# Convolution kernel and four batches' routing moved into the attention layer's last body, with a loop-free stage behind it

## Chip, cores and metric

One core of a Trainium2 chip runs the whole program as one launch. The metric is device time in microseconds, lower is better; every time below is of this one core.

## What is computed

Two transformer-like layers over x of shape (16, 512, 128), 16 batches b of 512 tokens (four tiles of 128 tokens each) and 128 channels. In the second layer the attention is a long convolution whose kernel is made by Fourier transform, and the feed-forward part is a mixture of 8 experts with the top 2 by a router. Cut from the reference:

```python
xn = layernorm(x); s = attn0(xn); g = silu(ffn0(xn)); x = x + s * g      # layer 0: softmax, 16 heads
xn = layernorm(x)
AB = rfft(pad(ab)); K = AB[128:] / AB[:128] + h_0[:, None]               # convolution kernel k: 64 taps each
k = irfft(K, n=1024)[:, :512]
y = irfft(rfft(k.T, n=1024) * rfft(xn, n=1024, axis=1))[:, :512]         # s of layer 1
router_logits = einsum('bth,eh->bte', xn, router_w); top 2, softmax over the two
h1 = gelu(einsum('bth,efh->btef', xn, w1) + b1); out = h1 @ w2 + b2, of the two experts, weighted
x = x + y * silu(mixed_output)
```

## The kernel before

There are four parts, each behind a barrier for all engines: `layer0`, `route_and_convolve`, `experts` and `combine`. All data are float32.

**`layer0`** goes through 16 bodies, one for each batch, of 16 steps. Body 0 and bodies 13 to 15 are written out, the others are a loop (`bodies`, L200). In a step TensorE makes the scores of one group of four heads and one tile of keys for ScalarE's four exponentials (L599), the scores for the row maxima of a later step, and the product of the previous step's probabilities with v (L714). One piece of "side" work goes with each step, by the list SIDE: projections, the gate's matrices, transposes of x, always for a following batch; "max1" (transposes of the row maxima, step 5) is the batch's own, "proj" (step 9) the output projection of the batch before. In the last body, batch 15's, 14 of 16 steps have no side work, and TensorE runs a filler product there (`keep_awake`). SyncE's queue in a body is: q and k of the next batch (two DMAs of 1 MB), the second half of the previous batch's y and its denominators (`move_y`), its inverses (`spread_inverses`), the row maxima of the second half (`place_maxima`), the first half of y, and later the q and k parts. GpSimd's order in a body is: y of the batch before times its inverses (L382), its gate (three operations, L387 to L391), its normalisation (L351 to L358), with splits and products for later batches between. The second layer norm's output `res.xn` of a batch is finished one body later, that of batch 15 behind the last body, in a chain of single operations of ScalarE, SyncE, VectorE, GpSimd and TensorE.

**`route_and_convolve`** (L885) does two things. *Routing*, for each batch: fetch of its normalised x to a fixed tile (L1057), four transposes (L1120), copy (L1070), scores against 8 experts (L1127), choice of the top two on VectorE (`choose`, from L1246), rank of every token within its expert by matmuls with a triangular matrix (L1135 to L1139), place on VectorE (`place_tokens`, to L1286), copy of rows (L1065), and on GpSimd eight indirect DMAs of 128 rows each (L1378) that put the rows, sorted by expert, into memory. *Convolution*: the kernel k is made first (spectrum L1166, division L1304 to L1319 on VectorE, inverse transform L1180, all on the way to a store to memory), then for each quad of four channels SyncE loads a Toeplitz matrix of 1 MB (`toep`, two buffers), VectorE picks the quad's columns of x out of `res.xn` (L1211), TensorE multiplies (L1150, 16 instructions), ScalarE copies reversed (L1079), TensorE turns (four transposes, L1158), VectorE writes the four copies and three sums (L1218, L1222).

Batches 0 and 1 are routed around the making of k, 2 to 5 in a loop without convolution, and 6 to 15 with three quads each. TensorE's order in such a body is:

```python
product(q, p)
turn(q - 2, p)
turn_x(b, par)
product(q + 1, 1 - p)
turn(q - 1, 1 - p)
score(b, par)
product(q + 2, p)
turn(q, p)
rank_tokens(b)
```

GpSimd's trains 0 and 1 are written out, 2 to 15 are in a loop. Rows have two buffer sets. After the last train come fill rows and the experts' counts; `experts` reads the sorted rows.

## Time and profile before

| | |
|---|---|
| median of three runs | 1584.65 us (1583.71 to 1589.16) |
| the profiled execution's own time | 1584.49 us |
| its span in the profile | 1582.7 us, mean granted clock 0.921 |
| TensorE, VectorE, ScalarE, GpSimd busy | 81%, 65%, 55%, 35% |

The span is what the profiler sees from the first to the last instruction; 1.8 us of the time lie around it. Granted clock is TensorE's, 1.00 being 2.4 GHz and 0.50 being 1.2 GHz. A row's bracket tells how long its engine was idle before and which instruction released it. "PEld" is TensorE's loading of the stationary operand.

### The profile page before, as it was taken

The numbers are of one execution on the slowest core, as the hardware profiler recorded it, in microseconds if no ns is written. First come the engines' busy times: TensorE is split into PE (matmuls) and PEld (weight loads), VectorE is DVE, ScalarE is ACT, GpSimd is POOL, SyncE is SP. The second block draws the span as 40 slices with busy tenths as digits, with TensorE's granted clock in tenths as the row PEclk, the third lists the DMA queues.
The fourth block names the chain that finished last, engine by engine and source line by source line (L and its number), as shares of the span: only waits on it lengthen the run. The fifth ranks groups of instructions, "written<-read, shape, count | busy, mean of one in ns | idle before, by whom it ended". The sixth has DMA issues, their size and how long they took to land. (4 is left out here: it accounts for less than half of the span.)

```text
span 1582.7 us, 30204 instructions
## 1 busy us (share of the span) xinstructions
PE 1280.8 (81%) x8112; PEld 662.8 (42%) x8112; DVE 1030.0 (65%) x2496; ACT 870.5 (55%) x1682; POOL 553.7 (35%) x543
## 2 busy tenths in 40 slices
PE   5889999999999999999899993426566399999980
PEld 2423433343333333333333332213233287888770
DVE  1878888888888888888778811524454254454447
ACT  0277777777777777777777771212222244444432
POOL 2122342333234333323322222562545344444440
PEclk9999999999999999999999995657877599999995
DMA  6322212231221132122303001337767222222229
GB/s 225 107 79 101 103 53 70 103 106 50 69 103 66 56 107 102 53 70 99 103 20 107 11 13 65 116 148 241 235 216 222 62 66 62 66 64 65 61 59 318
DMA packets 109858, 160.12 MB, mean 101 GB/s; under 512 B 17489, under 2 KB 47761, under 8 KB 109394
## 3 DMA queue, kind: packets, MB, share of 16 engines
q1 hardware_dynamic: 100242, 141.14, 27.6%
q0 software_dynamic: 8448, 17.58, 3.2%
q10 hardware_dynamic: 1088, 0.54, 0.1%
q8 instruction: 25, 0.41, 0.1%
q14 instruction: 55, 0.45, 0.1%
HBM read 104.20 MB, written 49.77 MB: 97 GB/s over the span
## 5 line engine op out<-in xcount | busy, mean ns | idle before, releaser
L447 DVE TENSOR_REDUCE row_max<-ps_max 128x2 f32<-128x1024 f32 x512 | 620.1, 1220 | 146.1 <-PE ps_max L632 144.7
L599 ACT ACTIVATE probs<-ps_exp 128x512 f32<-128x512 f32 x1024 | 559.2, 602 | 209.0 <-PE ps_exp L632 205.1
L632 PE MATMUL ps_exp<-q_op,k_op 32*128 32x512 f32 x1024 | 317.2, 496 | 3.8 <-ACT probs L599 3.5
L632 PEld LDWEIGHTS ps_exp<-q_op,k_op 32*128 32x128 f32 x1024 | 138.8, 181 | 352.7 <-ACT probs L599 308.8
L714 PE MATMUL ps_y<-probs,v_aug 128*32 128x512 f32 x2048 | 274.6, 606 | 5.1 <-issue 4.8
L632 PE MATMUL ps_max<-k_op,q_op 32*128 32x512 f32 x1024 | 253.6, 495 | 2.1 <-DMA k_op<-k_parts_scratch 1.0
L1482 ACT ACTIVATE hidden<-ps_h,b 128x256 f32<-128x256 f32 x268 | 118.5, 473 | 161.2 <-PE ps_h L1459 154.2
L1525 POOL DMA_INDIRECT y_scratch<-result,goes_to x134 | 128.4, 958 | 157.4 <-DVE result L1510 142.8
L1378 POOL DMA_INDIRECT sorted_scratch<-rows,place x128 | 123.3, 963 | 146.9 <-DVE place L1286 106.1
L351 POOL TENSOR_TENSOR rstd<-var_eps,minus_half 128x4 f32<-128x4 f32 x32 | 32.4, 1013 | 316.7 <-DVE var_eps L442 316.7
L1466 PE MATMUL ps_o<-w,hidden 128*128 128x128 f32 x1072 | 131.7, 276 | 0.0
L1459 PE MATMUL ps_h<-unit_xT,w 128*128 128x256 f32 x536 | 128.8, 384 | 2.4 <-DVE tails L1499 2.4
L1466 PEld LDWEIGHTS ps_o<-w,hidden 128*128 128x128 f32 x1072 | 125.3, 192 | 0.0
L375 POOL TENSOR_TENSOR hT<-silu_g,up 128x512 f32<-128x512 f32 x48 | 61.0, 1272 | 146.1 <-ACT up L579 146.1
L1459 PEld LDWEIGHTS ps_h<-unit_xT,w 128*128 128x128 f32 x536 | 97.8, 193 | 13.8 <-issue 3.0
L632 PEld LDWEIGHTS ps_max<-k_op,q_op 32*128 32x128 f32 x1024 | 94.8, 181 | 10.7 <-DVE row_max L447 5.4
L1150 PE MATMUL ps_conv<-toep,conv_in 128*32 128x256 f32 (+1 forms) x512 | 66.4, 650 | 32.9 <-DMA toep<-k_pad_scratch 13.7
L1508 DVE CAST goes_to<-tails 128x1 uint32 x134 | 20.6, 154 | 99.6 <-DMA y_scratch<-result,goes_to 84.0
L632 PE MATMUL ps_side<-xnT,wu 128*128 128x512 f32 x96 | 53.7, 641 | 34.8 <-DVE silu_g L465 34.8
L714 PEld LDWEIGHTS ps_y<-probs,v_aug 128*32 128x32 f32 x2048 | 40.5, 108 | 69.6 <-issue 67.2
L1079 ACT ACTIVATE by_time<-ps_conv 128x512 f32<-128x512 f32 x32 | 19.1, 596 | 89.2 <-PE ps_conv L1158 45.0
L632 PE MATMUL ps_side<-xnT,wg 128*128 128x512 f32 x96 | 53.7, 641 | 7.0 <-ACT v_aug L575 7.0
(160 smaller groups left out, 1454.7 us busy)
## 6 DMA issues: line engine op xcount, KB each, us to landing
toep<-k_pad_scratch SPq DMA_DIRECT2D x32, 1024.0 KB
q_op<-q_parts_scratch SPq DMA_DIRECT2D x16, 1024.0 KB, 5.6
k_op<-k_parts_scratch SPq DMA_DIRECT2D x16, 1024.0 KB, 8.5
unit_rows<-sorted_scratch SPq DMA_DIRECT2D x136, 66.0 KB
q_parts_scratch<-q_hi SPq DMA_DIRECT2D x16, 512.0 KB, 3.1
k_parts_scratch<-k_hi SPq DMA_DIRECT2D x16, 512.0 KB, 2.8
q_parts_scratch<-q_lo SPq DMA_DIRECT2D x16, 256.0 KB, 2.4
k_parts_scratch<-k_lo SPq DMA_DIRECT2D x16, 256.0 KB, 2.1
```

Source lines behind the costliest of these rows:

```text
L351: pool.tensor_tensor(rstd[k][:, :, 0], var_eps[k][:, :], minus_half[:, :], ALU.pow).then_inc(rstd_ready[k], 1)
L375: pool.tensor_tensor(hT[:, f, :], silu_g[f % 2][:, :], up[f % 2][:, :], ALU.mult).then_inc(h_ready, 1)
L447: dve.tensor_reduce(row_max[group // 2][:, t, head:head + 2], ps_max[u][:, :, :], AX.X, ALU.max)\
L599: act.activation(probs[s % 2][:, i, :], ps_exp[i % 2][:, :], ACT.Exp).then_inc(exp_done, 1)
L632: return pe.matmul(out, lhsT, rhs, start=True, stop=True)
L714: last = pe.matmul(ps_y[rows(i), :], frame, probs[s % 2][:, i, :], start=(s % HALF == 0), stop=(s % HALF == HALF - 1))
L1150: last = pe.matmul(ps_t[p][32 * i:32 * i + 32, 0:T - 256 * u], inputs[p][:, u, i, :, :].rearrange("p h b -> p (h b)"), toep[p][:, i, 256 * ...
L1378: pool.indirect_dma_start(dram["sorted"], bass.IndirectOffsetOnAxis(place[k][p][:, t:t + 1], 0), rows[k][p][:, t, :], None)\
L1459: pe.matmul(ps_h[f][:, 0:UNIT], w1[:, e, 128 * f:128 * f + 128], xT[:, :], start=True, stop=True).then_inc(h_scores, 1)
L1466: last = pe.matmul(ps_o[i][:, 0:C], hidden[:, f, 128 * i:128 * i + 128], w2[:, e, f, :], start=(f == 0), stop=(f == FE - 1))
L1482: act.activation(hidden[:, f, :], ps_h[f][:, 0:UNIT], ACT.Gelu, bias=b1[:, e, f:f + 1]).then_inc(h_ready, 1)
L1525: pool.indirect_dma_start(dram["y"], bass.IndirectOffsetOnAxis(goes_to[i][:, 0:1], 0), result[i][:, :], None)\
```

## The change

In the last body of `layer0` the fillers give way to the making of k and the routing of batches 0 to 3; the division lies in pieces over VectorE's steps 5 to 14. GpSimd issues the trains of batches 0 to 2 there and three DMAs of batch 3's. SyncE loads the inverse transform's tables and copies rows by DMA. The rest of the inverse comes behind the last step, and ScalarE stores k and loads the first two matrices. In the stage behind, nothing loops; batches 4 to 15 have 32 quads between them (2.67 each), the Toeplitz matrices have four buffers (in the storage of q and k's operands), the product reads its weights straight out of `res.xn`, the transposes too, and rows have three buffer sets. The diff's core:

```diff
+ROUTED = 4
+ROW_SETS = 3
+TOEPS = 4
 # layer0, SyncE
+                    for part in range(2):
+                        sp.dma_start(inv[part], dram["inv"][:, part, :, :]).then_inc(inv_loaded, 16)
+                    sp.dma_start(nyq_row, dram["nyq"]).then_inc(inv_loaded, 16)
+                    for n in range(ROW_SETS - 1):
+                        sp.wait_ge(xn_ready[1], n + 1)
+                        route.copy_rows(sp, res, n)
                 if not is_first(b):
                     move_y(b - 1, 1)
                     spread_inverses(b - 1)
...
 # layer0, GpSimd
+                if not exists(b + 1):
+                    route.scatter(pool, dram, 0)
                 if not is_first(b):
                     gate_out(b - 1, 1 - par, side_of(b, "proj") + 1)
...
+                    route.scatter(pool, dram, 1)
                 if not is_first(b):
                     normalise(b - 1, b - 1, 1)
+                if not exists(b + 1):
+                    route.scatter(pool, dram, 2)
...
             normalise_y(B - 1)
+            route.scatter(pool, dram, 3, range(0, 3))
             gate_out(B - 1, (B - 1) % 2, side(B - 1, STEPS) + 1)
 # layer0, VectorE, step s of the last body (divide(s) holds the division's pieces)
+                        n, then = divmod(s - 6, 2)
+                        if 0 <= n < ROUTED:
+                            if then:
+                                route.place_tokens(dve, banks, n)
+                            else:
+                                route.choose(dve, banks, n)
+                        divide(s)
 # layer0, ScalarE
+                        if 0 < s <= FT:
+                            act.wait_ge(spec_made, s)
+                            act.activation(spec[:, s - 1, ...], ps_side[:, :], ACT.Copy).then_inc(spec_copied, 1)
...
+            act.dma_start(dram["k_pad"][:, 0:T], kernel_rows[:, :]).then_inc(k_stored, 16)
+            act.wait_ge(k_stored, 32)
+            for q in range(2):
+                load_toep(act, dram, route, ops, q)
             from_side("proj", B - 1, (B - 1) % 2, side(B - 1, STEPS))
 # layer0, TensorE, in place of the filler
+            def instead_of_side(s):
+                if s < FT:
+                    spectrum(s)
+                if s == 4:
+                    last_frequency()
+                n, then = divmod(s - 4, 2)
+                if s >= 4 and not then:
+                    if n < ROUTED:
+                        pe.wait_ge(xn_ready[1], n + 1)
+                        route.turn_x(pe, res, banks, n)
+                    if 0 <= n - 1 < ROUTED:
+                        route.rank_tokens(pe, banks, n - 1)
+                if s >= 5 and then and n < ROUTED:
+                    route.score(pe, banks, n)
+                if s in (7, 11, 13, 14):
+                    wait(pe, side_free, side(B - 1, s))
+                    keep_awake()
+                if s == STEPS - 1:
+                    back(0)
+                    back(1)
 # behind the last body
+            for n in range(2, 2 * FT):
+                back(n)
+            last_back()
 # route_and_convolve
+            for q in range(2, NQ):
+                wait(sp, convolved, q + 1 - TOEPS)
+                load_toep(sp, dram, route, ops, q)
+                if q == TOEPS - 1:
+                    weights.load(sp, dram)
...
+                for u in range(2):
+                    for i in range(CG):
+                        last = pe.matmul(ps_t[p][32 * i:32 * i + 32, 0:T - 128 * u], res.xn[:, u::2, CG * q + i], toep_of(ops, q)[:, i, 128 * u:],
+                                         start=(u == 0), stop=(u == 1))
...
+            for b in batches:                       # TensorE; convolve(q) is product(q), turn(q - 1)
+                qs = quads(b)
+                route.turn_x(pe, res, banks, b)
+                convolve(qs[0])
+                route.score(pe, banks, b)
+                convolve(qs[1])
+                route.rank_tokens(pe, banks, b)
+                for q in qs[2:]:
+                    convolve(q)
...
+            for b in batches:                       # ScalarE
+                route.copy_x(act, banks, b)
+                reverse(qs[0])
+                reverse(qs[1])
+                route.exp(act, b)
+                for q in qs[2:]:
+                    reverse(q)
+                route.fetch_rows(act, res, b)
...
+            for b in batches:                       # VectorE
+                out(qs[0] - 1)
+                route.choose(dve, banks, b)
+                out(qs[0])
+                route.place_tokens(dve, banks, b)
+                for q in qs[1:-1]:
+                    out(q)
...
+            route.scatter(pool, dram, ROUTED - 1, range(3, SCATTERS))      # GpSimd
+            for b in batches:
+                route.scatter(pool, dram, b)
```

The sum out of PSUM has four copies and two additions, whose halves lie interleaved. The row maxima's buffer is one instead of two, and `combine` keeps the second experts' rows in the matrices' storage.

## Rows read from the trace of the kernel before

**Rows 1.** Stretches of the span, busy time of each engine in them; granted clock, DMA share, GB/s

```profile
916.00:951.00 35.00, 34.53 (x170) 11.71 (x169) 1.42 (x9) 25.32 (x48) 8.16 (x7) 1.00 0.04 14
...
974.30:1056.70 82.40, 38.28 (x192) 25.95 (x192) 37.42 (x219) 16.61 (x32) 38.99 (x41) 0.56 0.39 145
...
1086.70:1234.70 148.00, 93.11 (x777) 49.18 (x766) 75.52 (x573) 36.07 (x71) 68.92 (x72) 0.78 0.68 211
```

**Rows 2.** Timeline of the stage's front: start, duration, engine, line, idle before and releaser

```profile
977.72 1.87 PE L1127 MATMUL ps_s<-rw,xnT_now 128*128 128x8 f32 x8 [0.69 <-ACT xnT_now L1070]
979.52 7.19 PE L1166 MATMUL ps_conv<-taps,fwd 64*128 64x256 f32 x16
...
990.00 0.41 DVE L1305 TENSOR_SCALAR s_all<-s_all 128x512 f32<-128x512 f32 x1
...
1004.64 9.60 PE L1180 MATMUL ps_nyq<-s_all,ratio 128*128 128x512 f32 x16
```

**Rows 3.** Timeline, GpSimd's trains of indirect DMAs and the first load behind them

```profile
1023.04 0.96 POOL L1378 DMA_INDIRECT sorted_scratch<-rows,place  x1 [6.45 <-DVE place L1286]
...
1034.73 0.96 POOL L1378 DMA_INDIRECT sorted_scratch<-rows,place  x1 [1.91 <-issue]
...
1138.23 0.96 POOL L1378 DMA_INDIRECT sorted_scratch<-rows,place  x1 [6.64 <-DVE place L1286]
...
1154.68 0.96 POOL L1378 DMA_INDIRECT sorted_scratch<-rows,place  x1 [6.65 <-DVE place L1286]
...
1243.58 0.96 POOL L1378 DMA_INDIRECT sorted_scratch<-rows,place  x1 [0.30 <-issue]
...
1253.12 0.94 SPq L1436 DMA_DIRECT2D unit_rows<-sorted_scratch  x2
```

**Rows 4.** Timeline, results of TensorE inside the trains of 1023.04 and 1138.23 and who takes them

```profile
1023.48 1.87 PE L1127 MATMUL ps_s<-rw,xnT_now 128*128 128x8 f32 x8 [0.69 <-ACT xnT_now L1070]
...
1025.39 0.19 DVE L1246 COPY logits<-ps_s 128x32 f32<-128x32 f32 x1 [3.16 <-PE ps_s L1127]
...
1028.07 0.25 PE L1139 MATMUL ps_rank<-hot_both,before 128*128 128x8 bf16 x4
...
1028.95 1.11 PE L1120 MATMUL ps_x<-ident,xn_now 128*128 128x128 f32 x4 [0.63 <-issue]
...
1032.75 0.17 DVE L1276 TENSOR_TENSOR taken<-ps_rank,taken 128x8 f32<-128x8 f32 x1 [4.09 <-remote]
...
1034.19 0.60 ACT L1070 ACTIVATE xnT_now<-ps_x 128x512 f32<-128x512 f32 x1 [5.29 <-remote]
...
1141.40 0.96 PE L1127 MATMUL ps_s<-rw,xnT_now 128*128 128x8 f32 x8
...
1143.39 1.50 PE L1150 MATMUL ps_conv<-toep,conv_in 128*32 128x512 f32 x16 [1.03 <-DMA toep<-k_pad_scratch]
...
1148.22 0.19 DVE L1246 COPY logits<-ps_s 128x32 f32<-128x32 f32 x1 [3.04 <-remote]
```

**Rows 5.** Groups by line in 1050 to 1260: busy, mean ns, idle before and releasers

```profile
L1218 DVE COPY s_all<-ps_conv 128x64 f32 (+1 forms) x128 | 19.7, 216 | 19.7 <-PE ps_conv L1158 9.8 <-remote 8.0 <-issue 1.8
...
L1211 DVE COPY conv_in<-xn_all 128x64 f32 (+1 forms) x128 | 18.6, 234 | 41.1 <-PE ps_conv L1150 19.4 <-remote 18.0 <-issue 3.8
L1150 PEld LDWEIGHTS ps_conv<-toep,conv_in 128*32 128x32 f32 x512 | 17.4, 132 | 66.2 <-issue 52.5 <-DVE conv_in L1211 9.8 <-DMA toep<-k_pad_scratch 3.3
```

**Rows 6.** Timeline of the last body: a filler of TensorE, and the chain behind the last step

```profile
927.25 0.91 PE L632 MATMUL ps_side<-wu,wg 128*128 128x384 f32 x2
...
951.32 0.60 ACT L605 ACTIVATE y_raw<-ps_y 128x512 f32<-128x512 f32 x1 [1.19 <-PE ps_y L714]
...
961.33 1.26 POOL L382 TENSOR_TENSOR yT<-y_rows,inverse 128x512 f32<-128x512 f32 x1 [18.82 <-DMA inverse<-scratch_inverses]
...
965.50 1.26 POOL L387 TENSOR_TENSOR s_out<-s_out,bp_row 128x512 f32<-128x512 f32 x1 [2.90 <-ACT s_out L570]
```

**Rows 7.** One stretch, same columns as rows 1: weights, matrices and a train at once

```profile
1023.04:1034.73 11.69, 3.52 (x26) 2.94 (x26) 3.62 (x31) 2.70 (x6) 7.65 (x8) 0.50 1.05 425
```

More of the change, by code:

```diff
@@ L774, in one @@
                         what = SIDE[s]
+                        if what == "max1" and not exists(b + 1):
+                            pe.wait_ge(spec_copied, FT)
                         if what == "max1" and is_first(b):
@@ L1157, in turn @@
                 for t in range(TT):
-                    last = pe.transpose(ps_b[p][:, t, :, :].rearrange("p c b -> p (c b)"), by_time[p][:, 128 * t:128 * t + 128], res.ident[:, :])
+                    last = pe.transpose(ps_b[q % 2][:, t, :, :, :].rearrange("p c b h -> p (c b h)"), by_time[q % 2][:, 128 * t:128 * t + 128], res.ident[:, :])
                 last.then_inc(time_turned, 1)
-            pe.wait_ge(early.loaded, early.LOADS)
-            turn_x(0, 0)
-            score(0, 0)
-            for f in range(FT):
-                for part in range(2):
-                    pe.matmul(ps_spec[:, f, part, :], fwd[:, part, 128 * f:128 * f + 128], taps[:, :], start=True, stop=True)
@@ L1167, in _ @@
-            pe.matmul(ps_nyq[0:1, 0:2 * C], fwd[:, 0, L // 2:L // 2 + 1], taps[:, :], start=True, stop=True).then_inc(transformed, 1)
-            rank_tokens(0)
-            def route(b, par):
-                turn_x(b, par)
-                score(b, par)
-                rank_tokens(b)
-            route(1, 1)
-            pe.wait_ge(inv_loaded, 32)
-            pe.wait_ge(divided, 1)
-            for f in range(FT):
-                for part in range(2):
-                    pe.matmul(ps_k[:, :], ratio[:, part, f, :], inv[:, part, f, :], start=(f == 0 and part == 0), stop=False)
@@ L1181, in _ @@
-            pe.matmul(ps_k[:, :], nyq_ratio[0:1, :], nyq_row[0:1, :], start=False, stop=True).then_inc(inverted, 1)
-            only_route(pe, route)
-            product(0, 0)
-            product(1, 1)
-            def one(b, q, par, p):
-                product(q, p)
-                turn(q - 2, p)
-                turn_x(b, par)
-                product(q + 1, 1 - p)
-                turn(q - 1, 1 - p)
-                score(b, par)
-                product(q + 2, p)
-                turn(q, p)
-                rank_tokens(b)
@@ L1197, in _, with convolve @@
-            bodies(pe, one)
-            turn(NQ - 2, 0)
-            turn(NQ - 1, 1)
+            def convolve(q):
+                product(q)
+                if q:
+                    turn(q - 1)
+            for b in batches:
+                qs = quads(b)
+                route.turn_x(pe, res, banks, b)
[5 more added lines that the diff above has]
+                    convolve(q)
@@ L1200, in _ @@
+            turn(NQ - 1)
             load_ends(pe)
@@ L1203, in _, with out @@
         def _(dve):
-            xn = res.xn[:, :, :].rearrange("p (b t) c -> p t b c", b=B)
             s_out = s_all[:, :, :].rearrange("p (b t) c -> p t b c", b=B)
-            def pick(q, p):
-                wait(dve, convolved, q - 1)
-                for t in range(TT):
-                    last = dve.tensor_copy(inputs[p][:, t // 2, :, t % 2, :].rearrange("p c b -> p b c"), xn[:, t, :, at(q)])
-                last.then_inc(picked_in, 1)
-            def out(q, p):
+            def out(q):
+                if q < 0:
+                    return
+                at = slice(CG * q, CG * q + CG)
+                halves = [ps_b[q % 2][:, :, :, :, h].rearrange("p t c b -> p t b c") for h in range(2)]
@@ L1223, in out @@
+                last.then_inc(whole_out, 1)
+                dve.wait_ge(whole_out, q + 1)
+                for t in range(2, TT):
+                    last = dve.tensor_tensor(s_out[:, t, :, at], halves[1][:, t - 2, :, :], s_out[:, t, :, at], ALU.add)
                 last.then_inc(spread, 1)
-            for k in range(2):
-                for p in range(2):
-                    last = dve.memset(rows[k][p][:, :, C:], 0.0)
-            last.then_inc(cleared, 1)
+            route.clear(dve, [ROW_SETS - 1])
@@ L1347, in _ @@
-            bodies(dve, one)
+            dve.tensor_copy(fill_rows[:, :, C], route.fill_numbers).then_inc(fill_step, 1)
+            for b in batches:
+                qs = quads(b)
+                out(qs[0] - 1)
[4 more added lines that the diff above has]
+                    out(q)
             def done(ins, n):
```

728 lines of the change are left out of this document (363 added, 365 removed).

## The prediction

> **What bounds the kernel now.** I read the busy time by stage first [rows 1]. The attention layer's last body ends at about 951 us and is TensorE's: 34.53 of 35 us busy. Then comes the chain of batch 15's y, projection, gate and normalisation, one instruction after the other, to 974.3, then the routing and convolution stage to 1234.7, where TensorE is 38.28 of 82.4 us busy in the front and 93.11 of 148.0 behind it, and no other engine nor the DMA (share 0.68) is full. So this stage waits on order, not on work. Its front is a chain [rows 2]: transpose of x, score, the spectrum (7.19 us at the low clock), on VectorE the division from 990.0 and one batch's choice (some 12 and 2.5 us), at 1004.64 the inverse transform (9.60 us), and only then a first convolution matrix.
>
> Behind it, GpSimd's queue sets the beat [rows 3]: each batch has a train of eight indirect DMAs at 0.96 us and 0.30 us between them, 9.79 us in all. While batches are only routed, the next train comes 1.9 us after the last ends (beat 11.7 us); where three channel quads go with each batch it comes 6.65 us later (beat 16.45 us; 148.0 us for nine trains). 1253.12 us, 8.6 us after the last train's end (1243.58 + 0.96), is where the experts' first load goes.
>
> Why 6.65 us? The late results tell [rows 4]. The score matmuls of one batch are over at 1142.36 us, inside the train of 1138.23. VectorE, idle, takes them only at 1148.22, when that train is over, and the profile names a remote releaser. The rank matmuls that start at 1028.07 last 0.25 us and are taken at 1032.75; the transposes of 1028.95 to 1030.06 at 1034.19. TensorE's results reach the waiters 4 to 6 us late in the later part of a train; those of a train's first three microseconds come on time (score over at 1025.35, taken 1025.39). So a beat holds: train, then whatever of score, choice, rank and place has not been passed by then.
>
> **The last body.** Per matmul kind, I price at full clock, taking half of the cold rows as TensorE's granted clock in this body is 1.00 against 0.56 in the stage [rows 1, 2]. Spectrum: 7.19/2 = 3.6, last frequency 0.5, four transposes of x at 1.11/2 [rows 4], with their waits 0.65 each: 2.6, four scores 4.2 (1.87/2 and a little), four ranks 2.0, two terms of the inverse 1.2: 14.1 us. Ten of fourteen fillers go; one lasts 0.91 us [rows 6] and some 0.84 stand beside nothing: -8.4. Net +5.7; ScalarE's added copies (four spectra, four of x) make some steps its own: +1, so +6.7 us. VectorE's part (division 12 us, choices and places 4 x 3.8, row maxima beside) goes on idle time, as 1.42 of 35 us are busy [rows 1]: 0, and up to +5 if one step's pieces outlast the step. SP's two 1 MB loads and four row copies stand ahead of the move of y and the denominators; y of batch 14 has slack, since in the ordinary bodies two 1 MB loads of q and k stand in the same place: 0, up to +5, which would hold the row maxima of batch 15's second half, as SP moves those behind the inverses.
>
> GpSimd: train 0 can start when batch 0 is placed, at step 7 of 16, some 925 us by steps of 3.1 us (16 from 900.5 to 950), and stands ahead of batch 14's gate: that gate, the statistics that VectorE makes of it and VectorE's pieces queued behind them come 2 to 3 us later, on idle time. Trains 1 and 2 stand around its normalisation, and all are done near 964 us, before the last y can come (958 + 10): 0. Three scatters of batch 3 (3.8 us) then stand ahead of the last gate, where 2.9 us were idle (962.59 to 965.50, [rows 6]): +1.3 us with the issue around it. The rest of the inverse (fourteen matmul passes, some 6.5 us) lies in the y chain's 10 us after the last evacuation (951.32 to 961.33); the kernel's store and two loads stand ahead of ScalarE's last evacuation with 1.6 us to spare: 0, up to +3.
>
> Late results have a price here too, as the exponentials wait on TensorE: two trains lie in the body, at some 4 us each [rows 4], +8 us (between 0, if they stay on time, and +11 by the 5.29 us row with ScalarE's two buffers gone). The third lies in the y chain behind GpSimd itself. Sum: the stage behind starts 6.7 + 1.3 + 8 = 16 us later, at 974.8 + 16 = 990.8.
>
> **The stage.** Gone: spectrum, division, inverse, four batches' trains (two unrolled, two of the beat 11.7), picks (four of 234 ns a quad, three quads a beat, [rows 5]), fetches of x for the transpose. Added: one sum reads its halves out of PSUM interleaved; the copies go four at 216 ns with two sums instead of three [rows 5]; VectorE had 75.5 of 148 us of work [rows 1] and loses the picks, so it bounds nothing. The product streams 512 and 384 columns instead of 512 and 256, +17% of 1.50 us [rows 4]: 1.75, and 2.8 at the low clock for the first. Transposes, score, two products: first train at 14 us after the start (1.1 transposes + 0.7 copy + 2.8 cold product + 1.9 score + 2.5 choice + 4 product and turn + 1 rank and place), beside five scatters left of batch 3: 1004.8 us.
>
> Then eleven beats. Order in each: transpose of x, one product and turn, score, another, rank, two times in three a third product. In before's beat the score stood behind two products and two turns; now one. When a train ends at E, its held results come out: rank to place 1.3 us, next train at E + 2. TensorE meanwhile makes a product and turn (2.2 us) and the score: E + 3.4, 1.4 us inside the new train, where results come on time. Then choice (2.5 us, E + 6), with the second product beside it, and the rank at some E + 6.5, 4.5 us inside the train: held until that train ends. So the beat of the routing-only batches, 9.8 + 2 = 11.8, should hold itself. Against that: 2.67 quads at 2.2 us and 1.6 us of routing are 7.5 us, in a window of 5.5 us before results are held; one turn spills (0.66). I take 12.5. Bounds: 10.8 us without late results (2.67 matrices of 1.05 MB and eight scatters of 128 rows x 528 bytes are 3.34 MB; 211 GB/s at a share of 0.68 [rows 1] is 310 at a full one; GpSimd's own train with its start is 10.1), and 9.8 + 6.65 - 0.6 (a pick) = 15.8 if the score stays late [rows 3, 5]. Weights (4.7 MB) and two more matrices at the start take about 16 us at 425 GB/s [rows 7], beside the first two batches, which have four matrices: 0.
>
> Last train starts 1004.8 + 11 x 12.5 = 1142.3, ends 1152.1, first expert load 8.6 later: 1160.7 against 1253.1 [rows 3], -92.4. Against the profiled execution's 1584.49 us (span 1582.7 and 1.8 around it; the median is 1584.65): **1492**. The rest is untouched.
>
> **The strided weights.** The product's 32 stationary columns are now read straight from the normalised x, a column every 1 KB, where the picks laid them side by side. The trace has no such load: contiguous ones are 132 ns [rows 5]. VectorE's copies out of PSUM step 64 bytes and take 216 ns for 64 elements against 190 for 32 contiguous, so a step as such costs it nothing seen. I take 0, between 0 and several tenths of a microsecond a load. The Trainium skill's page SBUF — State Buffer, section "Door 1: The DMA port swizzle", says that each access that crosses to a new 16-byte line pays a penalty, and for fp32 that is every column here; it speaks against this step, and by it the beat would be TensorE's. No run here shows the size yet.
>
> **The rivals.** (a) *Nothing is late* when the loops are gone (0.22): the body shift is 8, first train 12.5 behind 982.8, eleven beats of 10.8, then 18.4: 1132.5, so 1464 us. For: trains 0 and 1, outside GpSimd's loop, show no late result. Against: they had none due in their middle. (b) *The score stays late* (0.24): a load or a turn makes it miss the first 3 us; 1004.8 + 11 x 15.8 + 18.4 = 1197, so 1528. For: seven of nine beats of before. (c) *The gain is half eaten* (0.08): the body stretches 20 to 40 us by choices behind row maxima and trains, or loads hold the products at a beat of 15 to 18: 1540 to 1580. (d) *Slower by the strided loads* (0.04): 32 products have from 1000 to 1258 us, so 8.0 us each; less turn and routing 1.4 and the stream of 1.75 leaves 4.9 us over sixteen loads, 0.30 above the 132 ns. From 0.43 us a load the kernel is slower; at 0.6 it would be some 1670 us. For it: the address step; against: nothing in the rows costs by its step. That the change doesn't do what it says can't be told from (b) or (c) by time alone, and is in them.
>
> **How the numbers follow.** My case has 0.42, with 1481 to 1509 by a beat of 11.5 to 14. The likeliest is 1492. The range to 8 in 10 takes (a) in with its lower edge and (b) with the body's unknown +8: 1456 to 1538. About 0.3% is what a measurement of this kernel tells from no change. Faster by more: 0.42 + 0.22 + 0.24 + 0.07 = 0.95; same 0.01; slower 0.04.
>
> **What would show it.** Trains every 12.5 us, next one about 2 us after the last ends, VectorE's wait for ranks (not for scores) on a remote releaser; score taken within 3 us of a train's start. The body some 15 us longer, with two gaps of 4 us on ScalarE. Weight loads of the product at 0.13 us. Wrong if the beat is over 14 or under 11, if idle time stands on the matrices' loads, or if the body grows by over 25 us.

## The result and the profile after

| | before | changed |
|---|---|---|
| median of 8 runs each | 1586.50 us (1583.71 to 1589.16) | 1533.67 us (1527.68 to 1537.60) |
| ratio to before | 1 | 0.9663 [0.9646, 0.9681] |
| profiled execution (span) | 1584.49 us (1582.7) | 1532.44 us (1530.6) |
| last body, first to last exponential | 49.0 us | 69.7 us |
| last normalisation's end | 974.3 us | 1009.7 us |
| last train's start | 1234.7 us | 1181.25 us |
| experts' first matmul | 1255.7 us | 1209.15 us |

The kernel is faster by 52.8 us, 3.4%. The forecast was 92 us (1492 us), and the time lies inside the range, near its upper end. The stretches of the changed kernel, with the columns of [rows 1]:

```profile
904.00:954.00 50.00, 48.06 (x286) 23.13 (x282) 33.80 (x135) 32.16 (x65) 17.18 (x17) 0.82 0.36 111
954.00:986.00 32.00, 27.47 (x93) 8.47 (x92) 9.38 (x38) 9.37 (x18) 16.14 (x16) 0.70 0.11 35
986.00:1009.70 23.70, 2.05 (x8) 1.78 (x8) 1.42 (x9) 0.60 (x1) 11.04 (x10) 0.52 0.42 121
...
1072.50:1181.30 108.80, 87.36 (x623) 44.60 (x623) 49.15 (x377) 24.93 (x52) 61.56 (x65) 0.89 0.64 213
```

The body's last 20 us and the inverse transform behind it (954 to 986) have TensorE busy for 27.47 of 32 us at a granted clock of 0.70: it is at 1.2 instead of 2.4 GHz up to 956.3 us and from 959.7 to 976.8. In the first stretch the clock is 1.00 up to 935.8 us and 0.5 behind it. The steady part of the stage (1072.5 to 1181.3) has eight trains, 13.6 us each in the mean (seven beats of 13.3 to 13.5 and one of 14.9), and no engine is full: DMA 0.64, TensorE 80%.

The beat, from the timeline of the changed kernel, 1141 to 1155 us:

```profile
1141.06 0.96 POOL L315 DMA_INDIRECT sorted_scratch<-rows,place  x1 [3.46 <-ACT rows L229]
...
1141.33 0.97 PEld L197 LDWEIGHTS ps_s<-rw,xnT_now 128*128 128x128 f32 x8 [1.01 <-ACT xnT_now L218]
...
1142.42 0.19 DVE L259 COPY logits<-ps_s 128x32 f32<-128x32 f32 x1 [0.83 <-PE ps_s L197]
...
1144.86 0.24 PE L210 MATMUL ps_rank<-hot_both,before 128*128 128x8 bf16 x4
...
1152.45 0.17 DVE L290 TENSOR_TENSOR taken<-ps_rank,taken 128x8 f32<-128x8 f32 x1 [5.50 <-remote]
1152.51 0.60 ACT L218 ACTIVATE xnT_now<-ps_x 128x512 f32<-128x512 f32 x1 [6.02 <-remote]
...
1154.40 0.95 POOL L315 DMA_INDIRECT sorted_scratch<-rows,place  x1 [3.48 <-DVE place L300]
```

The score of 1141.33 is over and taken within 1.4 us of the train's start, as the forecast had it. The rank matmuls of 1144.86 last 0.24 us; VectorE, waiting, takes them at 1152.45, 7.3 us late, behind the train's end (1150.92) by 1.5 us. ScalarE's copy of the next transposes comes with it. Then place and 3.5 us of GpSimd's idle time in all. [rows 4] show the same for the kernel before.

ScalarE's two longest waits for the exponentials' scores in the last body, and TensorE at the end of the first:

```profile
938.38 1.09 ACT L983 ACTIVATE probs<-ps_exp 128x512 f32<-128x512 f32 x2 [0.54 <-PE ps_exp L1033]
...
941.55 0.79 PE L1033 MATMUL ps_exp<-q_op,k_op 32*128 32x512 f32 x2
...
943.79 1.08 ACT L983 ACTIVATE probs<-ps_exp 128x512 f32<-128x512 f32 x2 [4.32 <-PE ps_exp L1033]
...
944.44 1.28 PE L1033 MATMUL ps_exp<-q_op,k_op 32*128 32x512 f32 x2 [0.23 <-ACT probs L983]
...
961.54 1.08 ACT L983 ACTIVATE probs<-ps_exp 128x512 f32<-128x512 f32 x2 [3.49 <-remote]
```

The first row's pair is followed by 4.32 us of nothing on ScalarE: train 0 runs from 931.76 to 942.16. But only the end of this wait is a late result. The scores that it waits for end at 942.34 and are told some 1.4 us later; before them TensorE makes the output projection and the router's scores at 1.2 GHz, and it is idle for 0.23 us in all. The 3.49 us ahead of 961.54 lie behind train 1 (950.05 to 960.13): these scores end at 958.60 and are told 2.9 us late, and TensorE is idle for 2.6 us. In the second profile of the same kernel ("changed, again" below) the two are told 3.2 and 2.8 us late.

The chain behind the last body, where [rows 6] have 10.0 us from the last copy of y to GpSimd's product:

```profile
973.17 2.08 PE L1140 MATMUL ps_max<-q_op,tanh_g 128*128 128x512 f32 x2
...
976.85 1.06 PE L1115 MATMUL ps_y<-probs,v_aug 128*32 128x512 f32 x8
...
977.99 0.60 ACT L989 ACTIVATE y_raw<-ps_y 128x512 f32<-128x512 f32 x1 [3.62 <-PE ps_y L1115]
...
980.49 0.53 SPq L588 DMA_DIRECT2D dens<-scratch_dens  x1
...
984.35 0.16 DVE L930 TENSOR_TENSOR xnT<-ps_max,h 128x1 f32<-128x1 f32 x1 [15.45 <-PE ps_max L1143]
...
985.03 0.54 DVE L801 RECIPROCAL inverses<-dens 128x64 f32<-128x64 f32 x1
...
987.26 0.37 ACTq L93 DMA_DIRECT2D q_op<-k_pad_scratch  x1
987.57 0.61 SPq L598 DMA_DIRECT2D inverse<-scratch_inverses  x1
...
995.91 1.26 POOL L701 TENSOR_TENSOR yT<-y_rows,inverse 128x512 f32<-128x512 f32 x1 [15.98 <-DMA inverse<-scratch_inverses]
```

Here it takes 17.9 us. (The copy itself comes 3.6 us behind the last exponential's end where it was 1.2: the first two terms of the inverse, 973.17 to 976.9 at the low clock, stand ahead of TensorE's last product with v, which itself lasts 1.06 us as before.) The denominators' load was issued at 980.49, but VectorE's reciprocal comes at 985.03, behind the kernel rows, which it takes first and which wait for the inverse transform. Then the spread of the inverses, issued at 987.57, runs together with two 1 MB matrices issued at 987.26 and 987.66, and lands 8.3 us later; in the kernel before it took 3.3 us (958.05 to 961.33).

The stage's end, against the last row of [rows 3]:

```profile
1190.09 0.95 POOL L315 DMA_INDIRECT sorted_scratch<-rows,place  x1 [0.30 <-issue]
...
1206.45 0.95 SPq L1507 DMA_DIRECT2D unit_rows<-sorted_scratch  x2
1206.60 1.17 POOL L1590 DMA_DIRECT2D result<-const_ident  x2 [15.55 <-POOLq L1276]
```

From the last indirect DMA's end to the experts' first load it is 15.4 us where it was 8.6: GpSimd's wait in its sequencer is 15.55 us, against 8.73 before. The instruction in it is the drain at the stage's end, 8.31 us in the changed kernel and 1.37 before.

### The profile page after: what moved, and what is told of

The parts are those of the page before. It is cut to its first block and busy times, and to the rows that moved or that the text cites. A ratio compares the mean times of both kernels' runs of the same rounds, so it can differ in the third digit from the quotient of the medians.

```text
span 1530.6 us, 29388 instructions
## 1 busy us (share of the span) xinstructions
PE 1286.0 (84%) x8092; PEld 663.9 (43%) x8092; DVE 1010.0 (66%) x2343; ACT 855.9 (56%) x1661; POOL 555.1 (36%) x543
## 5 line engine op out<-in xcount | busy, mean ns | idle before, releaser
L1115 PE MATMUL ps_y<-probs,v_aug 128*32 128x512 f32 x2048 | 280.0, 617 | 5.1 <-issue 5.1
L1553 ACT ACTIVATE hidden<-ps_h,b 128x256 f32<-128x256 f32 x268 | 118.7, 473 | 155.6 <-PE ps_h L1530 137.7
L315 POOL DMA_INDIRECT sorted_scratch<-rows,place x120 | 116.2, 968 | 96.9 <-issue 31.7
L1530 PEld LDWEIGHTS ps_h<-unit_xT,w 128*128 128x128 f32 x536 | 97.8, 193 | 13.8 <-issue 3.1
L1344 ACT ACTIVATE by_time<-ps_t 128x512 f32<-128x512 f32 x32 | 19.1, 598 | 115.4 <-remote 65.0
L1523 PE MATMUL ps_unit_x<-ident,unit_rows 128*128 128x128 f32 x136 | 29.5, 299 | 36.5 <-DMA unit_rows<-sorted_scratch 32.2
```

Of the source, the lines that this page charges most:

```text
L315: pool.indirect_dma_start(dram["sorted"], bass.IndirectOffsetOnAxis(self.place[k][p][:, t:t + 1], 0), self.rows[k][p][:, t, :], None)\
L1115: last = pe.matmul(ps_y[rows(i), :], frame, probs[s % 2][:, i, :], start=(s % HALF == 0), stop=(s % HALF == HALF - 1))
L1523: last = pe.transpose(ps_x[:, 128 * i:128 * i + 128], rows[i][:, 0:C], res.ident[:, :])
L1530: pe.matmul(ps_h[f][:, 0:UNIT], w1[:, e, 128 * f:128 * f + 128], xT[:, :], start=True, stop=True).then_inc(h_scores, 1)
L1553: act.activation(hidden[:, f, :], ps_h[f][:, 0:UNIT], ACT.Gelu, bias=b1[:, e, f:f + 1]).then_inc(h_ready, 1)
```

## The experiments

Each kernel is compared with the kernel before on its own chip (medians there 1594.56, 1588.77 and 1584.62 us). The experts' part behind its first matmul, the same code in all, took 320 to 327 us by execution, so a stage's gain is read at the experts' first matmul, and the ratio beside it. The changed kernel's own two profiles differ there by 3.3 us (1209.15 and 1205.8), so smaller differences at this point say nothing.

| | ratio to before | last body, us | experts' first matmul, us |
|---|---|---|---|
| changed, again | 0.9677 [0.9648, 0.9705] | 69.7 | 1205.8 |
| trains in fours | 0.9635 [0.9580, 0.9689] | 63.9 | 1204.1 |
| trains in twos | 0.9898 [0.9836, 0.9960] | 62.2 | 1253.2 |
| order of the tail | 0.9598 [0.9554, 0.9643] | 70.0 | 1203.4 |
| trains behind the body | 0.9686 [0.9624, 0.9748] | 57.6 | 1216.0 |
| weights late | 0.9627 [0.9601, 0.9653] | 69.2 | 1199.9 |
| train 3 not split | 0.9656 [0.9615, 0.9697] | 69.7 | 1209.5 |
| more fillers | 0.9679 [0.9648, 0.9709] | 68.6 | 1205.3 |
| score early | 0.9711 [0.9660, 0.9762] | 69.2 | 1198.6 |
| three combined | 0.9603 [0.9576, 0.9629] | 69.3 | 1191.9 |
| combined, body paced | 0.9564 [0.9534, 0.9595] | 65.5 | 1204.1 |
| two matrix buffers | 0.9762 [0.9732, 0.9791] | 69.2 | 1218.9 |

### What holds TensorE's results: trains in fours and in twos

```diff
         for n in which:
             k, t = divmod(n, TT)
+            if n and n % 4 == 0:       # 2 in the second kernel
+                pool.wait_ge(self.scattered[p], 16 * (SCATTERS * (b // ROW_SETS) + n))
             pool.indirect_dma_start(...)
```

> Each train of eight indirect DMAs waits, before its fifth, until the first four have landed. Theory A (TensorE's results are held while indirect DMAs are outstanding, and come out when these have drained): a train grows from 9.8 to some 12 to 14 us, but results come out at its middle, some 6 us behind its start, the rank among them, so the next train follows within 0.5 us of the last one's end: beat 12.5 to 14 us against 13.4, time within 1% of the changed kernel; the last body's steps 9, 11 and 12 shrink from 7.6, 6.6 and 6.8 us to 5 or less. Theory B (they are held for the whole of GpSimd's train, whatever is outstanding): the next train still comes 3.5 us behind the end, beat 16 to 17.5 us, time 30 to 45 us longer than the changed kernel.

> Each train waits after every two indirect DMAs until they have landed. Theory A: no result of TensorE is more than 3 us late, the exponentials of the last body wait on it for 1 to 2 us at a time at most, so the last body is 8 to 12 us shorter than in the changed kernel unless its clock stays at 0.5; the train grows to 16 to 22 us and then is the beat itself: 11 beats x 3 to 8 us, 30 to 90 us longer than the changed kernel. Theory B: beat is train plus 3.5 us, 20 to 25 us, and results stay late until each train ends.

In fours, a train takes 11 to 15 us, but the next often follows 0.3 to 1.7 us behind it, the mean beat is 14.1 us against 14.0 to 14.1 in the changed kernel's two profiles (theory B's 16 to 17.5 is out), and the body is 5.8 us shorter. In twos, the beat is 18.2 us, the train itself, and the kernel loses 44 us against the changed one, but the holds are gone. I compared the semaphore updates by TensorE's instructions with those instructions' modelled ends, from 1060 to 1240 us: in the changed kernel 47 updates come over 0.4 us late, 4.1 us in the mean and 7.7 at most; in twos 6 do, 1.4 us at most. In fours 50 do, 3.3 us in the mean and 10.0 at most, so in this stage they don't bring the results out at a train's middle: one train's second half and the next one's first often follow each other after 0.3 us. In the body (931 to 982 us) the changed kernel has 11 late updates, up to 4.1 us; fours have 4, at most 1.3 us, twos one of 0.7 us, and the kernel without trains there none. So the hold depends on how closely the indirect DMAs follow each other without a wait for their landing, not on GpSimd's having a train in hand as such: theory A. Whether their number or their traffic does it, these runs don't separate. The body in twos, same columns as [rows 1]:

```profile
931.00:939.00 8.00, 7.22 (x66) 4.11 (x58) 5.69 (x35) 5.37 (x12) 4.04 (x4) 1.00 0.35 106
939.00:947.00 8.00, 7.09 (x60) 3.44 (x52) 5.76 (x28) 5.21 (x12) 5.03 (x5) 1.00 0.19 58
947.00:955.00 8.00, 3.22 (x30) 1.30 (x26) 7.21 (x33) 2.46 (x6) 5.80 (x6) 0.83 0.28 82
955.00:968.00 13.00, 13.00 (x51) 3.64 (x43) 5.18 (x22) 5.91 (x12) 8.55 (x10) 0.71 0.10 32
```

The clock stays at 1.00 through the whole of train 0 (931.0 to 945.8) and into train 1, and falls only in TensorE's pause of 948.2 to 953.0 (3.22 of 8 us busy in the third row). That pause is not a hold:

```profile
945.24 2.02 DVE L293 TENSOR_TENSOR picked<-hot,rank 128x32 f32<-128x32 f32 x2
...
949.06 1.75 DVE L834 TENSOR_TENSOR up<-v_aug 128x512 f32<-128x512 f32 x1
...
952.76 0.19 DVE L273 TENSOR_TENSOR hot_both<-hot 128x32 bf16<-128x32 f32 x1
...
953.01 0.22 PE L206 MATMUL ps_max<-hot_both,before 128*128 128x8 bf16 x2 [4.78 <-issue]
```

The ranks of batch 3 wait for VectorE's choice, and VectorE is late with it: it has the places of batch 2 and pieces of the division in its queue, and while GpSimd runs the gate (945.80 to 950.26) two products that took 0.29 us elsewhere take 2.02, and one of 0.69 us takes 1.75.

### What the trains cost the body: trains behind it, and more fillers

```diff
-ROUTED = 4
+ROUTED = 3
-                    route.scatter(pool, dram, 0)      # and 1, 2, in the last body
...
             normalise(B - 1, B - 1, 1)
+            route.scatter(pool, dram, 2)              # 0 and 1 first in the next stage
```

> Three batches are routed in the last body instead of four, and none of the trains is issued there: batch 2's comes behind the last normalisation, those of 0 and 1 at the next stage's start. Theory A (trains stall the body and, with the stall, TensorE's clock falls to 0.5): no step of the last body is over 4.5 us, the granted clock stays at 1.0 in it, and from its first to its last exponential it takes 54 to 57 us instead of 70. Theory B (the added work with its small matmuls lowers the clock, whatever the trains do): clock of 0.5 in steps 8 to 14 again and 64 us or more. The total says little: three trains that lay beside the body are now on the path, 1530 to 1555 us.

Without trains the body takes 57.6 us, yet one step has 6.2 us, and the granted clock falls all the same, for 13.7 us:

```profile
930.00:938.00 8.00, 7.22 (x52) 4.32 (x44) 5.69 (x35) 5.09 (x11) 0.00 (x0) 0.76 0.28 81
938.00:946.00 8.00, 7.78 (x42) 2.98 (x41) 5.26 (x25) 3.84 (x8) 4.01 (x3) 0.50 0.05 14
946.00:954.00 8.00, 7.57 (x35) 2.51 (x31) 7.72 (x27) 5.11 (x10) 2.21 (x2) 0.88 0.00 0
```

Both theories hold in part. TensorE was 0.78 us without work for VectorE's choice (up to 932.68), then had ranks of 8 columns, a wide product and the projection, and the clock fell at 934.2. The changed kernel's first fall is the same one and not the hold's: it comes at 935.8 us (938.3 in its second profile), behind the same pause of 0.78 us, and ahead of the first long hold (from 942.34). Trains in fours have it too, at 938.0, with no update over 1.3 us late. In twos it doesn't come, though the pause is there as well; what tips it stays open. The changed kernel's second fall, at 959.7, comes 0.1 us after TensorE began the pause that train 1 makes (0.3 us in its second profile), so that the hold brings it about is not shown either.

Of the body's 20.7 us, 8.6 are left without trains (with one batch's routing less, some 2 us by my estimate), and 10 to 12 go with the trains, holds and low clock together. Fours, with the same four batches and hardly a hold, take back 5.8 of them.

```diff
-                if s in (7, 11, 13, 14):
+                if s in (6, 7, 8, 10, 11, 12, 13, 14):
```

> In the last body TensorE's filler runs in steps 6, 8, 10 and 12 as well. Theory A (TensorE's clock falls in steps 8 to 14 because of its pauses and thin small matmuls, and 40 us at 0.5 cost more than the trains' holds): the granted clock stays at 1.0 at least until the first hold is over or longer, steps 9 to 14 take 4 to 6 us, body 5 to 12 us shorter in spite of four fillers of 0.5 to 0.9 us. Theory B (the holds bring the clock down whatever TensorE does between them): the clock falls at 936 us again and the body is 2 to 5 us longer.

The clock fell at 943.9 instead of 935.8 us, in the first hold (TensorE idle from 941.5 to 944.6), and again at 964.4; the body took 68.6 us. The fillers put off the first fall by 6 to 8 us, pay for themselves and no more (the ratio is the changed kernel's), and here the clock falls in a hold: theory B in that, though later.

### The tail

```diff
             bodies(one)
+            invert(B - 1)
             dve.wait_ge(inverted, 1)
             dve.tensor_tensor(kernel_rows[:, T - 1:T], ...)
             dve.tensor_copy(kernel_rows[:, 0:T - 1], ps_k[:, 0:T - 1]).then_inc(k_ready, 1)
-            invert(B - 1)
 # ScalarE
+            from_side("proj", B - 1, (B - 1) % 2, side(B - 1, STEPS))
             act.wait_ge(k_stored, 32)
             for q in range(2):
                 load_toep(act, dram, route, ops, q)
-            from_side("proj", B - 1, (B - 1) % 2, side(B - 1, STEPS))
```

> Behind the last body VectorE inverts batch 15's denominators before it takes the kernel rows, and ScalarE loads the first two matrices after its last evacuation instead of before. Theory A (the tail's 8 us more than before are VectorE's order, 4 us, and the inverse's spread standing behind 2 MB of matrices, 5 us): from the last evacuation of y to the next of GpSimd's operations on y 17.9 us shrink to 9 to 11 us; total 7 to 9 us less than the changed kernel, 1524 to 1527 us. Theory B (GpSimd's third train holds the results that the chain needs): 15 us or more stay, total within 3 us of the changed kernel.

From the last copy of y (978.9) to the product (989.18) it is now 10.3 us, the reciprocal at 983.17, and the spread lands 3.7 us after its issue at 985.49. So the tail's 8 us were order (2.7 us from the denominators' load to the reciprocal) and collision (4.6 us in the spread), theory A; one kernel has both edits, and these rows tell them apart. The last normalisation ends at 1003.0 instead of 1009.7 us. The total is 1529.38 us, 4.3 us below the changed kernel's on another chip and not the 7 to 9 expected; by the ratios (0.9598 against 0.9663 and 0.9677) it would be 10 to 12 us, and their intervals just miss each other. Which of the two sizes holds is not settled.

### The weights, and the split train

```diff
-                if q == TOEPS - 1:
+                if q == 15:
                     weights.load(sp, dram)
```

> The experts' weights (4.7 MB) are loaded behind matrix 15 instead of behind matrix 3. Theory A (the first two beats of the stage, 18.5 and 15.0 us, are long because matrix 4 and 5 stand behind the weights on SyncE's queue): both come to 13.5 us, some 6 us less in all, if the weights then find idle DMA time; 1526 to 1529 us. Theory B (they are long for another reason, TensorE's low clock at the stage's start): 18 and 15 us stay, total within 2 us of the changed kernel or a little longer.

In the changed kernel TensorE's only long wait for a matrix makes the first beat 18.5 us:

```profile
1038.70 3.17 PE L1368 MATMUL ps_t<-q_op,xn_all 128*32 128x512 f32 x16 [9.73 <-DMA q_op<-k_pad_scratch]
```

With the weights late the first beats are 13.4 us each, as theory A has it, 6.7 us less in all. Two later ones, from 1087.95 and 1130.24 us, are 15 us where the changed kernel has one such; the weights, issued at 1065 to 1068 us, are not beside them, and what makes them longer stays open. The stage from its first own train to its last is 151.1 us instead of 155.6: the gain is 4.5 us, not 6.

```diff
-            route.scatter(pool, dram, 3, range(0, 3))
...
-            route.scatter(pool, dram, ROUTED - 1, range(3, SCATTERS))
+            route.scatter(pool, dram, ROUTED - 1)
```

> Batch 3's train is issued whole in the stage behind; no three scatters stand ahead of the last gate. The gate can start 0.6 to 1.3 us earlier, as 2.9 of the 3.8 us are a wait for ScalarE's evacuation anyway. The second question is the stage's end: GpSimd's drain there took 8.31 us in the changed kernel and 1.37 before. Theory A (the drain depends on how the 128 indirect DMAs are divided between the two stages, 27 and 101): with 24 and 104 it takes another time, 1 to 8 us. Theory B (it depends on the loop-free code of the stage): 8.3 us again. Total 1525 to 1533 us.

From the product of y to the last normalisation's end 13.0 us instead of 13.8; nothing in the total. The drain took 8.55 us, and that at the end of the attention layer 2.96 instead of 3.21. Over the kernels it was 1.37 us with 0 and 128 indirect DMAs in the two stages, 1.35 with 8 and 120, 8.55 with 24 and 104, 8.31 with 27 and 101 (in all eleven profiles with this division). Theory B falls, as trains behind the body have the loop-free stage and 1.35 us; the division has a part in it, by what rule stays open.

### The beat: score early

```diff
-                convolve(qs[0])
                 route.score(pe, banks, b)
-                convolve(qs[1])
+                convolve(qs[0])
                 route.rank_tokens(pe, banks, b)
-                for q in qs[2:]:
+                for q in qs[1:]:
                     convolve(q)
```

> In the stage behind, TensorE scores a batch right after its transposes and ranks it after one product and turn, instead of two; ScalarE and VectorE follow that order. Theory A (the beat of 13.4 us is the train of 9.8, the hold of the rank's result until 1.5 us behind the train and 2 us of placing): the rank now comes within the first 3 us of a train, before results are held, so its place is there when the train ends; beat 10.5 to 12 us, total 15 to 30 us less than the changed kernel. Theory B (with 2.67 quads a beat TensorE's and the loads' work bounds it near 13 us): beat 13 us or more, total within 5 us.

(ScalarE's and VectorE's orders are changed to match, and ScalarE copies the rows earlier.) The usual beat stays 13.4 us, against my theory A, and for a reason that the timeline of 1116 to 1130 us shows:

```profile
1116.55 0.47 PEld L187 LDWEIGHTS ps_x<-ident,xn_all 128*128 128x128 f32 x4
...
1119.04 0.21 DVE L259 COPY logits<-ps_s 128x32 f32<-128x32 f32 x1 [1.18 <-PE ps_s L197]
...
1121.58 0.24 PE L210 MATMUL ps_rank<-hot_both,before 128*128 128x8 bf16 x4
...
1123.61 0.60 ACT L1344 ACTIVATE by_time<-ps_t 128x512 f32<-128x512 f32 x1 [5.72 <-remote]
...
1128.00 0.17 DVE L290 TENSOR_TENSOR taken<-ps_rank,taken 128x8 f32<-128x8 f32 x1 [1.25 <-remote]
...
1129.97 0.96 POOL L315 DMA_INDIRECT sorted_scratch<-rows,place  x1 [3.63 <-DVE place L300]
```

Everything moved later by one product: transposes of x start after the train does, not before, the rank is done 5.3 us inside the train, and its result is held again (taken at 1128.00). When a hold ends, TensorE works through the products that waited, then scores and ranks; the order within the beat only turns the circle. Nor would an earlier rank have been told for certain: from 1063.61 us on, the rank ended 3.0 us into a train and was held for 7.0 us. That does not prove theory B either: TensorE is busy for 76.7 of 95 us, and the beat from 1063.61 to 1075.56 is 12.0 us, behind one of 14.9. What the order gained is the first beats (13.3, 14.6 us instead of 18.5, 15.0) and an earlier first expert matmul. The total doesn't show it: its runs spread from 1527.2 (the profiled one) over 1537.5 and 1537.9 to 1552.1, and the ratio of 0.9711 is no better than the changed kernel's. It rests on the run of 1552.1 us, though; without that one it is about 0.968, the changed kernel's.

### Combined

The edits of the tail, the weights and the score together; the second kernel also has trains of batches 0 to 2 in twos and the fillers.

> The three edits that each made the routing stage end earlier, together: the tail's order, the weights behind matrix 15, the score right after the transposes. Alone they brought the experts' first matmul from 1209.1 us to 1203.4, 1199.9 and 1198.6. Theory A (they act at different places; the last two both on the first beats): first matmul at 1188 to 1194 us, beat still 13.4 us behind the first two, total 1512 to 1522 us. Theory B (what one gives back the next takes, as the tail's 6 us were a chance of that run): 1197 us or later, total 1525 us or more.

> As the combined kernel, and in the last body the trains of batches 0 to 2 wait after every two indirect DMAs for their landing, with fillers in steps 6, 8, 10 and 12 too. Theory A (results are held by outstanding indirect DMAs, and the clock falls with the holds): no wait of ScalarE on a held result over 2 us, granted clock 1.0 through the body, which takes 56 to 62 us instead of 69.7; first matmul of the experts 5 to 10 us before the combined kernel's. Theory B (VectorE, in order, waits for the gate that stands behind the now longer train 0): a pause of 4 us or more on TensorE in steps 11 to 13, the clock falls there, body 62 to 68 us, nothing gained against the combined kernel in total.

> The changed kernel itself, beside the others on the same chip, to compare them with: ratio 0.963 to 0.969 to the kernel before, last body 69 to 70 us, beats of 13.4 us, GpSimd's drain at the stage's end 8.3 us; the experts' part between 320 and 327 us.

The changed kernel again has 1534.07 us, 0.9677, and its experts' part took 327.2 us in this profile and 321.5 in the first, so the first matmul is 3.3 us earlier and the time the same.

The three together have theory A: first expert matmul at 1191.9 us, 1519.90 us in all, 0.9603 [0.9576, 0.9629], which beats the changed kernel beside it and the one before. They are worth less than their sum: 17.2 us at the first matmul against 5.8 + 9.3 + 10.6, as the last two both act on the first beats. Nor is the beat a steady 13.4 us behind the first two: single ones are 11.8 to 17.7 us, 13.8 in the mean. In the second the body is 65.5 us, without one update over 0.4 us late, and still with a step of 8.08 us in which ScalarE is idle for 5.56 us up to 958.48; the clock is low from 944.3 to 947.7 and from 954.5 to 964.8. So without holds the clock fell too. It is the pause that theory B names, but again by VectorE's own queue beside the gate, not by a wait for the gate. Its stage in the profiled execution, the slowest of its four runs, has two beats of 23 us, each behind two trains that follow each other after 0.3 us; the four runs spread from 1510.6 to 1532.0; its ratio of 0.9564 [0.9534, 0.9595] overlaps the first's interval. Whether it is better is not settled.

### Two matrix buffers

```diff
-TOEPS = 4
+TOEPS = 2
-                if q == TOEPS - 1:
+                if q == 3:
```

> The changed kernel with two of its four matrix buffers in use. Theory A (the beat is the train with its hold, the matrices come in time): a load can start only when the product two before is told as done, so loads fall into the holds; TensorE waits for matrices 10 to 25 us in all, beat 14 to 16 us, total 10 to 25 us longer than the changed kernel. Theory B (four buffers give nothing): beat 13.4 us, total within 5 us.

```profile
L1368 PE MATMUL ps_t<-k_op,xn_all 128*32 128x512 f32 (+1 forms) x240 | 40.4, 738 | 17.6 <-DMA k_op<-k_pad_scratch 14.0 <-issue 3.4
L1368 PE MATMUL ps_t<-q_op,xn_all 128*32 128x512 f32 (+1 forms) x240 | 37.8, 749 | 30.1 <-DMA q_op<-k_pad_scratch 29.9
```

Waits for matrices add up to 43.9 us (9.7 in the changed kernel), the mean beat is 15.4 us, the total 12.8 us longer (1546.47 against 1533.67; ratios 0.9762 and 0.9677): theory A.

## Why the prediction was right or wrong

The sign and the mechanism of the beat were right; the gain was 57% of the forecast (52.8 of 92 us). Its steps, against the profiled execution:

- **The body's added work**, +6.7 us: 8.6 us are left without trains, with a batch less; so it is nearer 10. VectorE's part was not free where its pieces and a choice met in one step. The step "price at full clock" failed: the granted clock went to 0.5 for 13.7 us even without a train.
- **The trains in the body**, +8: 10 to 12 us, and that the size is near is luck in part. ScalarE's two waits are there, 4.3 and 3.5 us, in the places named, but late results make only 1.4 and 2.9 us of them; the rest of the first is TensorE's work at 1.2 GHz. The low clock (20.5 us long from 935.8, 17.1 from 959.7) had no term, and it began ahead of the first hold.
- **The chain behind the body**, +1.3 for the scatters and 0 for all else: the scatters cost 0.8, but the rest +7.9 from the copy of y to the product, and 2.4 us because two terms of the inverse, at the low clock, stood ahead of TensorE's last product with v. This is the step that failed outright: "the rest of the inverse lies in the y chain's 10 us" looked at TensorE alone. VectorE takes the kernel rows ahead of the reciprocal (a queue I had not walked), and the two matrices on ScalarE, "with 1.6 us to spare", collide with a small DMA of another queue. The body's start is also 3.4 us later, 2.2 of them in the unrolled body 13, which the forecast did not have (1.6 to 4.0 us over the kernels here).
- **The stage's start**, 14 us: 16.0.
- **The beat**, 12.5 us: 13.4 in the steady part, 14.1 in the mean. The score is on time, the rank is held, as forecast. The size was off in "when a train ends at E, its held results come out": they come out 1.5 us behind E. [rows 4] had this already: the transposes were taken at 1034.19, 1.4 us behind that train's end, and only the rank at the end itself. Why all come late here is not shown; a train's last packet ends 0.9 to 2.1 us behind E in the steady part, and 0.9 to 1.0 in most trains of both kernels. And the first two beats (18.5 and 15.0) wait for a matrix behind the weights, which "beside the first two batches, which have four matrices: 0" had at nothing; it cost 6.7 us in these two, 4.5 in the stage. "A train's first three microseconds come on time" was too wide as well: of the updates that ended in a train's third microsecond 5 of 6 were late, one by 4.4 us.
- **The stage's end**, 8.6 us: 15.4, by GpSimd's drain. Nothing in the trace of before shows it.
- **The strided weights**, 0: a load takes 174 ns in the median where it took 110, and a product that has its data 1.82 us where 1.75 was forecast. The rows, before and after:

```profile
L1150 PEld LDWEIGHTS ps_conv<-toep,conv_in x188: 106/110/178, 1139.5 to 1199.3; 128*32 128x32 f32 x188
```

```profile
L1368 PEld LDWEIGHTS ps_t<-q_op,xn_all x144: 131/176/284, 1087.1 to 1170.1; 128*32 128x32 f32 x144
```

```profile
1142.32 1.82 PE L1368 MATMUL ps_t<-k_op,xn_all 128*32 128x512 f32 x16
```

What the Trainium skill's page SBUF — State Buffer says, section "Door 1: The DMA port swizzle", that each access crossing to a new 16-byte line pays, goes with these rows: 64 ns for 32 columns, 2 ns a column. But the loads lie beside the matmuls' streams, so only 0.07 us of it reach a product, and the rival of a slower kernel is out.

**Rivals.** (a) *nothing late without loops*: out, as the unrolled stage has 47 late updates. (b) *the score stays late*, 1528 us: its time came nearest, but not by its mechanism; the score was on time in every steady beat, and the missing 40 us lie to nearly half in the body and its tail. (c) names the body's growth and the wait for loads; the body grew by 20.7 us and the first beats waited, though the time stayed 6 us under its range. It had 0.08 and deserved more. By the prediction's own signs of being wrong, the mean beat of 14.1 is just past 14, and 9.73 us of idle time stand on a matrix's load; the body's growth is within its 25 us.

The sum of the misses up to the experts' first load: body and tail 19, start 2, beats 18, end 7, together 46 us; 1206.45 against 1160.7. The experts' part, 5 us shorter in this execution, gives back the rest.

## What to carry to other kernels

A train of indirect DMAs is not free beside other work: it holds TensorE's results while it drains. In the changed kernel one of the 14 updates due in a train's first two microseconds was late (by 0.85 us), and 49 of the 53 due in its third to ninth. Place what must be told in those first two, and keep long trains out of a body that TensorE bounds, or break them up (in fours the body was 5.8 us shorter). Ask of every stretch that new work goes into whether it will run at the full clock: this body ran 35 of its 69.7 us at 1.2 GHz, and that had no term. When work is moved into another stage's shadow, walk every engine's queue for what now stands ahead of the chain that sets the end, small DMAs among them; the 8 us here were two lines in the wrong order.

## What the runs showed of the hardware that was not expected

- TensorE's semaphore updates are late while several indirect DMAs of GpSimd are outstanding: up to 7.7 us with eight issued in a row, 1.4 us with two at a time. Its matmuls are drawn out as well: the product of 1055.16 us in the kernel with the early score takes 5.8 us instead of 1.8. Which path they share was not shown.
- SyncE's matrix loads go on inside a train: its queue moved 1.26 MB from 1127.6 to 1132 us, while the train of 1127.61 had no packet yet (the first is at 1132.27), and 1.72 MB beside the train's 0.47 MB from 1132 to 1138. So the hold is TensorE's updates', not the loads'.
- The granted clock fell though TensorE had paused for under 1 us: at 934.2 us without trains and at 938.0 with trains in fours, behind pauses of 0.78 us, and of 0.78 and 0.44 us. In twos the same 0.78 us were not followed by a fall. What decides is not shown.
- VectorE's operations beside GpSimd's gate (three products of 128x512) took 2.5 to 7 times their usual length: two of 128x32 2.02 us for 0.29, one of 128x512 1.75 for 0.69.
- GpSimd's drain at the stage's end took 8.31 us in the eleven profiles with the same division of indirect DMAs between the stages, 8.55 in one and 1.35 to 1.37 in two with other divisions.
